# Repeated columns of a transposed tile: written twice by the producer, or made by two half-width identity matmuls

### What does this kernel compute?

```python
h = layernorm(word_emb[ids] + pos_emb + type_emb[types]) * gamma + beta
h = h + attention(layernorm(h))          # qkv, softmax, projection
x = layernorm(h)
# experts 0-3: each token goes to the argmax of softmax(x @ Wsc + bsc)
common = gelu(x @ W1c[e] + b1c[e]) @ W2c[e] + b2c[e]
# tokens past an expert's capacity also go through experts 4-7
unique = gelu(x @ W1u[e] + b1u[e]) @ W2u[e] + b2u[e]
out = h + common + dropped * unique
```

### What was edited?

The rows `xn`, `att` (its first 192 columns), `xg` and `xrows` hold 192 columns and are written once. `transposed_twice` transposes columns 0 to 127 as before; then two matmuls against the identity, each with the 64 remaining columns as its weights, write the 64 rows into the lower and into the upper half of the partitions. `second_t` keeps the plain `transposed`. Semaphore counts follow. The first entry of the two lists of half writes is the whole row, the second the repeat.

```diff
-        xn = sb("xn", [P, 2, DX], F32)
+        xn = sb("xn", [P, 2, D], F32)
...
-        xg = sb("xg", [P, GB, DX], F32)
+        xg = sb("xg", [P, GB, D], F32)
...
                     sp.wait_ge(s_xn2, n + 1)
-                    upto(sp, s_x, 32 * n)
+                    upto(sp, s_x, 16 * n)
                     sp.dma_start(xrows[ds(n * P, P), 0:D], xn2[:, n % 2, 0:D]).then_inc(s_x, 16)
-                    sp.dma_start(xrows[ds(n * P, P), D:DX], xn2[:, n % 2, P:D]).then_inc(s_x, 16)
...
-                for lo, to in ((0, 0), (P, D)):
-                    pool.tensor_scalar(xn[:, n % 2, to:to + D - lo], h[:, n, lo:], mv[:, at, 1, 0:1], rstd[:, at, 1:2],
-                                       ALU.subtract, ALU.mult).then_inc(s_xn, 1)
+                pool.tensor_scalar(xn[:, n % 2, :], h[:, n, :], mv[:, at, 1, 0:1], rstd[:, at, 1:2],
+                                   ALU.subtract, ALU.mult).then_inc(s_xn, 1)
...
-                    for h0, at in ((0, 0), (P // HD, D)):
-                        g = HEADS - h0
-                        dve.tensor_tensor(att[:, at:at + g * HD].rearrange("p (h e) -> p h e", h=g),
-                                          o[:, h0:HEADS, 0:HD], rden[:, h0:HEADS, :].broadcast_to([P, g, HD]),
-                                          ALU.mult).then_inc(s_att, 1)
+                    dve.tensor_tensor(att[:, 0:D].rearrange("p (h e) -> p h e", h=HEADS), o[:, :, 0:HD],
+                                      rden[:, :, :].broadcast_to([P, HEADS, HD]), ALU.mult).then_inc(s_att, 1)
...
-                for lo, to in ((0, 0), (P, D)):
-                    dve.tensor_scalar(xn[:, 0, to:to + D - lo], h[:, 0, lo:], mv[:, 1, 1, 0:1], rstd[:, 1, 1:2],
-                                      ALU.subtract, ALU.mult).then_inc(s_xn, 1)
+                dve.tensor_scalar(xn[:, 0, :], h[:, 0, :], mv[:, 1, 1, 0:1], rstd[:, 1, 1:2],
+                                  ALU.subtract, ALU.mult).then_inc(s_xn, 1)
...
+            def transposed_twice(b, at, rows):
+
+                pe.transpose(bank[:, b, at:at + P], rows[:, 0:P], ident[:, :])
+                for half in (slice(0, D2), slice(D2, P)):
+                    ins = pe.matmul(bank[half, b, at + P:at + DX], rows[:, P:D], ident[:, :], start=True, stop=True)
+                return ins
+
...
-                        pe.wait_ge(s_xn, 2 * n + 2)
-                        ins = transposed(T_BANK, 0, xn[:, n % 2, :])
+                        pe.wait_ge(s_xn, n + 1)
+                        ins = transposed_twice(T_BANK, 0, xn[:, n % 2, :])
...
-                    pe.wait_ge(s_att, 2 * (n + 1))
-                    ins = transposed(T_BANK, DX, att[:, :])
+                    pe.wait_ge(s_att, n + 1)
+                    ins = transposed_twice(T_BANK, DX, att[:, :])
...
                 pe.wait_ge(s_gather[t % GB], 16 * (t // GB + 1))
                 upto(pe, s_xlo, t)
-                ins = transposed(4, 0, xg[:, t % GB, :])
+                ins = transposed_twice(4, 0, xg[:, t % GB, :])
...
-    args.append(nc.dram_tensor("xrows", (N, DX), mb.dt.float32).ap())
+    args.append(nc.dram_tensor("xrows", (N, D), mb.dt.float32).ap())
```

More of the change, by code:

```diff
@@ L408, in second_norm @@
                 upto(pool, s_X2, n - 1)
-                upto(pool, s_x, 32 * (n - 1))
+                upto(pool, s_x, 16 * (n - 1))
                 at = (n + LAG) % 2
@@ L457, in _ @@
                                scale_c.unsqueeze(2).broadcast_to([P, NT, TC]), ALU.mult).then_inc(s_pperm, 1)
-            pool.wait_ge(s_x, 32 * NT)
+            pool.wait_ge(s_x, 16 * NT)
             pool.wait_ge(s_out0, 16 * NT)
@@ L845, in last_second_norm @@
                 dve.wait_ge(s_X2, n - 1)
-                dve.wait_ge(s_x, 32 * (n - 1))
+                dve.wait_ge(s_x, 16 * (n - 1))
                 dve.wait_ge(s_xn2, n)
@@ L883, in body @@
                     logits_out(i - 4)
-                bn_aggr(1, i + 3, (i + 3 + 1) % 2, s_xn, 2 * (i + 3 - 1))
+                bn_aggr(1, i + 3, (i + 3 + 1) % 2, s_xn, (i + 3 - 1))
                 stats_of_h2(i - 2)
@@ L1245, in second_t @@
                     upto(pe, s_x2t, n)
-                    pe.wait_ge(s_att, 2 * clip(n + 3, NT))
+                    pe.wait_ge(s_att, clip(n + 3, NT))
                     ins = transposed(X2_BANK, 0, xn2[:, n % 2, :])
```

### What did one profiled run look like?

The page is one execution under the profiler, slowest core; times in us unless marked ns, Lnnn a source line. Parts: engine busy times, 40 slices in busy tenths (PEclk is TensorE's granted clock), DMA queues, the critical chain, the costliest instruction groups (busy, mean ns, idle before and its releaser), DMA issues.

```text
span 320.9 us, 9979 instructions
## 1 busy us (share of the span) xinstructions
PE 259.1 (81%) x3448; PEld 230.5 (72%) x3448; DVE 238.0 (74%) x661; ACT 203.5 (63%) x603; POOL 192.9 (60%) x208
## 2 busy tenths in 40 slices
PE   0068788999999999986406999998999999999930
PEld 0057667777777777864305999998999999889820
DVE  2577999798989898665584677789888777767620
ACT  1217787979797989892532544555666677887810
POOL 5678557677877565426027155665866767776450
PEclk9999999999999999999555899999999999999995
DMA  4761003413411011112973033332663214441000
GB/s 90 227 270 34 21 26 96 162 43 117 139 45 44 29 32 31 32 33 70 325 298 96 20 60 54 45 54 42 165 158 57 51 36 64 63 71 28 2 1 0
DMA packets 18289, 25.95 MB, mean 81 GB/s; under 512 B 6560, under 2 KB 14464, under 8 KB 18240
## 3 DMA queue, kind: packets, MB, share of 16 engines
q1 hardware_dynamic: 10944, 17.03, 15.9%
q0 software_dynamic: 7296, 8.28, 13.9%
HBM read 19.38 MB, written 7.01 MB: 82 GB/s over the span
## 4 chain that ended last, share of the span: by engine, by line
PE 50%; POOL 12%; DVE 12%; ACT 9%; issue 9%; DMA 3%; DVEq 0%; POOLq 0%; ACTq 0%
PE bank L1173 18%; PE bank L1429 11%; ACT probs L529 7%; POOL xn L400 4%; PE bank L1167 3%; POOL rstd L392 3%; PE bank L1425 2%; POOL h L375 2%; PE bank L1197 2%; PE bank L1426 2%; PE bank L1168 2%; PE bank L1427 2%; DMA h<-in_word,ids_sb 2%; POOL xn L411 2%; PE bank L1215 2%
## 5 line engine op out<-in xcount | busy, mean ns | idle before, releaser
L479 POOL DMA_INDIRECT out<-y,idx_out x34 | 55.5, 1634 | 42.8 <-DVE y L1104 38.2
L623 ACT ACTIVATE stage<-bank,b_sb 128x128 f32<-128x128 f32 x204 | 56.9, 367 | 22.0 <-PE bank L1173 22.0
L1173 PE MATMUL bank<-xg_hi,w 128*128 128x128 f16 x612 | 62.6, 223 | 0.0
L1173 PE MATMUL bank<-xg_lo,w 128*128 128x128 f16 x408 | 60.6, 223 | 0.0
L529 ACT ACTIVATE probs<-bank,negmax 128x128 f32<-128x128 f32 x192 | 53.5, 406 | 5.5 <-DVE negmax L829 5.5
L1173 PEld LDWEIGHTS bank<-xg_hi,w 128*128 128x128 f16 x612 | 53.2, 100 | 0.3
L467 POOL DMA_INDIRECT xg<-xrows,idx_in x34 | 36.9, 1086 | 14.1 <-issue 9.4
L1429 PE MATMUL bank<-e,stage 128*128 x228 | 41.3, 331 | 0.9 <-DVE yb L1097 0.9
L1173 PEld LDWEIGHTS bank<-xg_lo,w 128*128 128x128 f16 x408 | 40.7, 100 | 0.0
L829 DVE TENSOR_REDUCE negmax<-bank 128x3 f32<-128x384 f32 x64 | 34.4, 546 | 5.6 <-PE bank L1197 5.0
L1215 PE MATMUL bank<-ident,probs 128*128 128x128 f32 x192 | 33.6, 286 | 5.8 <-ACT probs L529 5.2
(11 more groups left out here) (218 smaller groups left out, 718.5 us busy)
## 6 DMA issues: line engine op xcount, KB each, us to landing
w_f<-in_wexp SPq DMA_DIRECT2D x8, 768.0 KB, 4.7
e<-in_wexp SPq DMA_DIRECT2D x4, 576.0 KB, 6.0
out<-h SPq DMA_DIRECT2D x16, 96.0 KB, 1.7
xrows<-xn SPq DMA_DIRECT2D x16, 96.0 KB, 1.9
h<-in_wexp SPq DMA_DIRECT2D x2, 576.0 KB, 7.2
stage<-in_wqkvp SPq DMA_DIRECT2D x2, 448.0 KB, 3.6
b_sb<-in_b SPq DMA_DIRECT2D x1, 768.0 KB, 8.6
probs<-in_wexp SPq DMA_DIRECT2D x1, 576.0 KB, 3.9
```

The lines of the kernel that those rows point to most:

```text
L479: pool.indirect_dma_start(out=out, out_offset=bass.IndirectOffsetOnAxis(ap=idx_out[:, o:o + 1], axis=0), in_=y[:, o % YB, :], in_offset=No ...
L623: ins = act_e.activation(act[:, par, f * P:(f + 1) * P], bank[:, 2 * par + half, (f % 3) * P:(f % 3 + 1) * P], ACT.Gelu, bias=b1_sb[:, ds( ...
L1173: ins = pe.matmul(out_ap, lhs, rhs, start=(n == 0), stop=(n == 4))
```

### How long did it take before?

| | before |
|---|---|
| time, median of 3 | 322.0 us (321.62 to 322.14) |
| profiled execution, its own time | 322.7 us |
| its span in the trace | 320.9 us |
| TensorE matmul busy | 259.1 us (81%) |
| VectorE busy | 238.0 us (74%) |
| ScalarE busy | 203.5 us (63%) |
| GpSimd busy | 192.9 us (60%) |

### What was expected?

TensorE was taken to carry the expert stage's chain and to limit what attention could win from GpSimd; 322.0 + 6.8 + 1.75 + 1.6 - 1.6 = 330.5 us, called 330, ranging from about 320 (full overlap) to about 338 (serial).

### What happened to the run time?

The kernel now needs 4.9% more time.

| | before | after |
|---|---|---|
| time, median | 322.07 us (321.62 to 322.23) | 337.88 us (336.83 to 339.22) |
| ratio after / before | | 1.0489 (95% interval 1.0461 to 1.0516) |
| profiled execution, its own time | 322.7 us | 337.0 us |
| its span in the trace | 320.9 us | 335.3 us |
| TensorE matmul busy | 259.1 us | 277.0 us |

The change makes the kernel 4.9% slower. Rows are rounded to 0.01 us, so that sums of rows can be off by 0.01. In the numbering of the kernel after, L1166 is the transpose of the first 128 columns, L1168 the two half-width matmuls, L1174 the first layer (and the projections in fp16), L1430 the second layer and L1198 the scores.

What follows compares the result with a forecast made beforehand.

Steps and rivals of the forecast that it cites:

- TensorE bounds the expert stage, and the transposes stand in its chain: Expert stage: TensorE carries the whole chain, tiles follow with no gap, and the second transpose stands in it at 0.11 us.
- A pair costs 0.31 us, 0.2 more than the transpose it replaces: Two half-width fp32 matmuls replacing the second transpose: 0.31 us taken, where four records one after another would be 0.45 us.
- 34 tiles lose 6.8 us: Expert stage: 0.2 us more for each pair than for the transpose, over 34 tiles, adds 6.8 us.
- 0.4 us more for the two pairs of an attention step: Attention stage: two pairs per sequence, in TensorE's chain just ahead of the scores, add 0.4 us a step.
- an expected floor of 7.91 us: Attention steps: 0.4 us more on TensorE raises the floor of two steps from 15.47 to 15.82 us.
- 3.35 was forecast: Attention stage: steady steps lose 5 x 0.35 = 1.75 us and four later steps lose 1.6 us.
- GpSimd's shorter write can win only what the next limit leaves, 0.45 us in two steps, and 1.6 us before the steady steps: Attention: of GpSimd's 0.82 us write only 0.45 could be won per two steps; two passes ahead win 1.6 us.
- Stores, gathers and VectorE's second write give next to nothing: Smaller stores and gathers, VectorE's shorter second write and the first gather: next to nothing won.
- If the halves overlap fully the kernel gets faster, about 320 us: Strongest way to the other side: halves overlap like quarters, a pair costs 0.14 us, time about 320 us; no chance given.
- if the records run one after another, about 338: Dearest case: the pairs' records run fully one after another, making the time about 338 us; no chance given.
- the serial case: The same dearest case: pairs run fully one after another, about 338 us.
- The quarter-width row: Profile row of 24 quarter-width matmul records taking 0.86 us, 0.036 us each, read as column groups overlapping.

### Why the prediction had the right sign and too small a loss

The cause of the measured time: each pair of half-width matmuls sends TensorE into weights of half the width and back, and at both changes of width its weight load stands idle and the next matmul starts late, about 0.1 us each time. With all of the change but the pairs (one plain transpose in the place of each) the kernel took 318.44 us, with them 337.88 us. Adding one half-width matmul to the kernel before at the same 66 places gave 344.2 us, adding both halves 344.9 us, adding one full-width matmul of twice the weights only 332.9 us.

The timeline of TensorE after shows one pair, in two windows of the trace (L1166 is the transpose of the first 128 columns, L1168 the pair, L1174 the first layer; the counts are the records that fall into each window):

```profile
268.07 0.27 PE L1166 MATMUL bank<-ident,xg 128*128 128x128 f32 x1
268.27 0.33 PE L1168 MATMUL bank<-ident,xg 128*64 128x128 f32 x2
...
268.43 0.28 PE L1168 MATMUL bank<-ident,xg 128*64 128x128 f32 x2
268.64 0.29 PE L1174 MATMUL bank<-xg_hi,w 128*128 128x128 f16 x2
```

Both halves start within 0.01 us of each other at 268.27, and their second records at 268.43. The first starts 0.20 us behind the full-width transpose, and the first full-width matmul 0.21 us behind the second records; between two full-width transposes of the kernel before, where they are L1167 and L1168, it was 0.11 us:

```profile
241.20 0.27 PE L1167 MATMUL bank<-ident,xg 128*128 128x128 f32 x1
241.31 0.27 PE L1168 MATMUL bank<-ident,xg 128*128 128x128 f32 x1
```

So the way in and the way out cost about 0.1 us each. The 0.16 us between the two records of a half is 0.05 more than the 0.11 between records at full width; why is not shown.

Point by point:

- *TensorE bounds the expert stage, and the transposes stand in its chain.* Right for a tile in the steady stretch, which went from 3.90 to 4.27 us, all of it at the pair and the first matmul behind it. It does not hold for the whole stage: in the kernel before, the chain ran through VectorE from 212 to 223 us, at the second routing, which sends the dropped tokens to experts 4 to 7.
- *A pair costs 0.31 us, 0.2 more than the transpose it replaces.* This is the step that failed. It was a choice between 0.45 us for records one after another and 0.14 us for records that overlap as those of the quarter-width matmuls do (attention's weighted sums, 32 columns of weights each). The halves overlap wholly (a second half adds 0.01 us), but a pair costs 0.37 us and 0.10 more at the matmul behind it, 0.36 us more than the transpose. The missing term is the trip into half width and back, 0.24 us: one half added to the kernel before costs 0.46 us, one full-width fp32 matmul, also of two records, 0.22 us.
- *34 tiles lose 6.8 us.* The expert stage, from the wait ahead of the first gather to the last scatter's issue, went from 143.52 (166.91 to 310.43 us) to 152.36 us, +8.84 us. At 0.36 us more a tile, 34 tiles would have added 12.2 us. Most of the difference lies in three places where the kernel before lost time already. The tile at the second routing, with the wait for VectorE, took 4.98 us before and 4.38 after. The last 12 steps from tile to tile took 42.1 us before, 3.38 to 3.71 us each, and 45.1 us after. And the step from the third tile to the fourth took 5.47 us at a mean granted clock of 0.78, so partly at 1.2 GHz, and 4.72 us after at 1.00, the full 2.4 GHz.
- *0.4 us more for the two pairs of an attention step.* Too small by the same term: 0.67 us, and a step of 8.18 in place of an expected floor of 7.91 us. From the second sequence's scores to the last weighted sum the stage went from 114.26 us (30.48 to 144.74 us) to 120.53 us, +6.27 us, where 3.35 was forecast. With 8.84 us in the expert stage, and with 0.67 us saved ahead of these scores and 0.11 us between the stages, that makes 14.3 us, the difference of the two profiled executions; the medians differ by 15.8 us.
- *GpSimd's shorter write can win only what the next limit leaves, 0.45 us in two steps, and 1.6 us before the steady steps.* The first half held: without the pairs the steps settled at 7.53 us, and the stage took 2.50 us less than before. The second did not: the second sequence's scores came 0.13 us earlier without the pairs and 0.67 us earlier with them. The shorter write moved the chain there onto a gather of embedding rows, which landed at 21.42 us without the pairs and at 20.94 us with them, where the second write had ended at 21.38 us. In all the single writes won 3.75 us, where the terms of the prediction give 5 x 0.45 + 1.6 = 3.85. That the sums agree is luck: between the two traces 0.1 us came ahead of the steady steps, 2.5 us in them, 0.4 us between the stages and 0.7 us in the expert stage.
- *Stores, gathers and VectorE's second write give next to nothing.* Nothing speaks against it: without the pairs the expert stage was 0.68 us shorter than before, and 0.6 us of that is the one step from the third tile to the fourth, 4.86 in place of 5.47 us, over which the granted clock was 0.89 in place of 0.78.
- *If the halves overlap fully the kernel gets faster, about 320 us; if the records run one after another, about 338.* The halves do overlap, and the time is 337.9 us all the same. That it agrees with the figure for the serial case is chance: a second half costs 0.01 us, and not 0.22, and the prediction's own terms give 339.2 us for that case. The quarter-width row that the overlap was read from holds 12 matmuls for one change of width, so the price of the change hardly shows in 0.036 us a record. A pair has two matmuls to carry it.

The trace of the kernel before did show the price: the loads of its quarter-width weights stood idle for 0.7 us in four turns, 0.17 us each ("issue", waiting for nothing that the profile shows), and the first of its scores started 0.20 us behind the transpose ahead of them (L1197 are the scores):

```profile
122.56 0.27 PE L1168 MATMUL bank<-ident,att 128*128 128x128 f32 x1
122.76 0.39 PE L1197 MATMUL bank<-k_sb,q_sb 32*128 32x128 f32 x4
```

The weights of the scores have 32 rows and all 128 columns, so a change in the number of rows shows the same delay as one of width. The prediction read the length of the quarter-width group and left out the idle time ahead of it.

The Trainium skill, TensorEngine Tiling (Array Packing), under Key Properties, says that tiles of one mode work independently, while "Changing tiling mode (not just tile) drains the TensorE". The runs agree as far as they show it: the second half added 0.01 us a tile, the trip into half width and back 0.24 us, with the weight load idle at both changes; that the engine drains in that time is the page's word, and no row here shows it. The Trainium skill, FP8 and Floating Point Precision, under TensorE Precision Notes, counts four passes through the array for true fp32. The rows here show an fp32 matmul as two records and no passes; the full-width matmul of 128 columns took 0.22 us, twice the 0.11 us of a transpose.

### What carries over to other kernels?

Count the changes of weight shape in TensorE's order, not only the records: one or two half-width matmuls between full-width ones cost about a quarter of a microsecond for the trip, so narrow work should stand in long groups, as the quarter-width matmuls do here. Putting narrow work next to other work of the same width might save a trip too; no run here tried it. Price a small group from a row of a group just as small, and read the idle time in front of its weight loads as part of it. Work that is taken off an engine wins only down to the next limit (here a step of attention went from 7.74 to 7.53 us, for 0.82 us of GpSimd's work removed), while work put onto the engine that carries the chain is paid in full, less the waits that were there already.

### What did the runs show of the hardware?

- Two fp32 matmuls with 64 columns of weights each, into the lower and the upper half of the partitions, start within 0.01 us and take 0.37 us together; one alone takes 0.36 us.
- With one half added to the kernel before, a weight load stands idle for 0.17 us ahead of it and again behind it, where loads of unchanged width have no such gap; the clock granted was 1.00 (2.4 GHz) in these stretches.
- The first matmul with weights of 32 rows and 128 columns starts 0.20 us behind a full transpose, where a second full transpose starts 0.11 us behind.
- One fp32 matmul with 128 columns of weights takes 0.22 us between full-width neighbours, less than one with 64, which takes 0.36 us and delays the next by 0.10.
